# Scattering rows to per-expert regions inside the attention loop of a two-layer attention and mixture-of-experts kernel

## Chip, core and metric

The kernel runs on one core of a Trainium2 chip. The metric is the device time of one execution in microseconds (us). A second figure, the span, runs from the first to the last instruction that the profiler recorded.

## What is computed

The input x has 4 batches of 1024 tokens with 128 channels. Two blocks follow each other, each with a residual around a layer norm of its result:

```python
x = x + layernorm(attn(layernorm(x)))      # 16 heads of 8 channels, rotary, causal
x = x + layernorm(ffn(layernorm(x)))
# ffn(x): hn = ln1(x); x = x + attention(hn)    (16 heads, not causal)
#         hn2 = ln2(x); idx = argmax(hn2 @ gate_w + gate_b)    (8 experts)
#         return x + relu(hn2 @ w1[idx] + b1[idx]) @ w2[idx] + b2[idx]
```

Only the expert that the gate picks has to be computed for a token, so the tokens are sorted by expert first.

## The kernel before

**Stages.** The program has three: the attention stage, a short sorting stage, and the expert stage. Each ends with a barrier of all engines.

**Attention stage.** It has 8 iterations i (N_IT): batch 0 to 3 of layer 1, then batch 0 to 3 of layer 2 (i = 4 to 7, batch b = i - B). In each, 4 groups g of 4 heads are attended in steps of one 128-key tile by 512 queries; in layer 2 a group has 16 steps, 8 for each half of the queries. A step is four score matmuls (L661), four exponentials on ScalarE (L751) and the weighing with V (L634). After each half ScalarE copies OB to OT (L685). For the next group VectorE takes maxima of scores (L784) from two PSUM slots, which TensorE fills (L559), and which the side matmuls (projections, transposes, logits) use in turn as well.

**What orders the work.** `plan()` writes one list of ticks, one per step, with the items beside it. Every engine walks through the same list and does its own share of each item, in order. `after_attention(i)` and `before_attention(i, stage)` give the steps at which items of the neighbouring iterations are placed: what follows the attention of i lies in iteration i + 1, and for the last iteration in a tail behind the loop. The maxima are spread over the steps of their group by cost, and `VECTOR_COST` holds what the planner charges to VectorE for side items. SP issues nearly all transfers, in the order of the list, and a wait of SP holds up what stands behind it.

**Around the change.** In layer 2, after the attention of a batch, "proj" writes Y (L805), RES becomes x plus attention (L816, L960) and is stored to xa_scratch (L515), "moe" normalises RES to Y, "ht" transposes Y (L602) and ScalarE writes T2 (L715), "lg" makes the logits (L606), VectorE finds the largest and writes the one-hot OH (L859 to L873), and "hn" scales Y on POOL (L949), which is stored to hn_scratch (L518). x1_scratch holds the residual of layer 1. The item "clear" fills sorted_scratch with rows of no token in eight transfers during iteration 4 (L501).

**Sorting stage** (L1029 to L1107). SP loads hn, xa and x1 of all batches back into TOK (L1033, 12 transfers), then the expert weights into W (L1036, 10 transfers). TensorE counts tokens by expert with two matmuls of OH (L1044). VectorE turns the counts into places of a dense order, with each expert rounded up to tiles of 128 rows, and into the table of the expert of each of 40 slots (L1061 to L1094). POOL scatters the 32 token tiles to sorted_scratch with indirect DMAs (L1104).

**Expert stage.** Four rounds of 10 slots run over 128-row tiles of sorted_scratch. SP loads a tile to XS (L1148). VectorE copies the weights of the slot's expert to WS with one copy of 1156 columns (L1181). TensorE transposes (L1272) and multiplies (L1282, L1292), ScalarE applies relu (L1258), VectorE adds and takes statistics (L1188, L1200), POOL computes the reciprocal root in two operations (L1223, L1226) which VectorE's norm waits for (L1192), and POOL scatters the result to the output (L1235). The order on VectorE for a slot is:

```python
pipeline(dve, [(add, 3), (bias, 1), (stats, 3), (fetch, 0), (grouped_in, 3), (norm, 4),
               (aggregate, 3), (finish, 4)], look_up)
```

## Time and profile before

| | us |
|---|---|
| time, median of 3 runs | 1694.66 |
| lowest and highest of them | 1691.27, 1697.32 |
| the profiled execution's own time | 1692.89 |
| its span | 1691.2 |
| attention stage, to the last one-hot copy | 0 to 1512.56 |
| sorting stage, to the first load of sorted rows | 1512.56 to 1570.23 |
| expert stage | 1570.23 to 1691.2 |

The rows name TensorE PE (PEld where it loads weights), VectorE DVE, ScalarE ACT, GpSimd POOL, SyncE SP (SPq: its queue of transfers). The stages follow each other on all engines, so the span is their sum. In the timeline a line is one instruction or several merged ones: start, duration, engine, line, operation, output and inputs with shapes, how many; in brackets the idle time of the engine before it and what ended that.

### The profile page before, as it was taken

What the parts mean: (1) busy time and instruction counts of PE and PEld (TensorE: products, weight loads), DVE (VectorE), ACT (ScalarE), POOL (GpSimd) and SP (SyncE); (2) the same over time, 40 slices, a digit from 0 to 9 for tenths busy, and PEclk for the clock granted to TensorE, in tenths of its full rate; (3) what the DMA queues carried; (4) which work ended last, traced back from release to release, by engine and by line L of the source; (5) the groups of instructions that cost most, each with busy time, mean ns of one, the idle gap of its engine ahead of it and who ended that gap; (6) DMA issues with size and microseconds to landing.
All of it is one profiled execution on the core that took longest, in us unless ns stands there. A gap on an engine that the chain in (4) does not pass through costs nothing. (4 is left out here: it accounts for less than half of the span.)

```text
span 1691.2 us, 25756 instructions
## 1 busy us (share of the span) xinstructions
PE 1365.6 (81%) x9453; PEld 638.6 (38%) x9453; DVE 1164.7 (69%) x1750; ACT 975.0 (58%) x2016; POOL 520.0 (31%) x696
## 2 busy tenths in 40 slices
PE   2389979888987988889998899988999999720775
PEld 1144444444443443333333333333333333220675
DVE  4467766875776577868897788867888887030575
ACT  0045665664565564567776677756777777600443
POOL 2224233424445251422004130222300030017587
PEclk9579999998998998899999999999999999955898
DMA  2231221312232231223132221012212000039331
GB/s 78 85 91 64 78 75 55 115 58 72 92 101 66 67 99 51 77 86 140 35 132 90 77 89 39 29 50 88 78 39 66 28 26 16 28 109 352 101 99 49
DMA packets 66121, 133.96 MB, mean 79 GB/s; under 512 B 7643, under 2 KB 42878, under 8 KB 61616
## 3 DMA queue, kind: packets, MB, share of 16 engines
q1 hardware_dynamic: 62672, 123.95, 23.7%
q0 software_dynamic: 3328, 8.41, 1.4%
q8 instruction: 74, 1.21, 0.3%
q14 instruction: 47, 0.39, 0.1%
HBM read 80.28 MB, written 59.28 MB: 83 GB/s over the span
## 5 line engine op out<-in xcount | busy, mean ns | idle before, releaser
L784 DVE TENSOR_REDUCE NM<-slot 128x2 f32<-128x1024 f32 (+2 forms) x896 | 953.5, 1106 | 277.4 <-PE slot L559 174.6
L751 ACT ACTIVATE PT<-stb 128x512 f32<-128x512 f32 x1664 | 863.7, 582 | 435.9 <-PE stb L661 434.0
L661 PE MATMUL stb<-QALL,KALL 64*128 64x512 f32 (+3 forms) x1792 | 587.8, 429 | 9.9 <-ACT PT L751 8.8
L559 PE MATMUL slot<-KALL,QALL 62*128 62x512 f32 (+3 forms) x1792 | 469.9, 461 | 119.5 <-DVE NM L784 88.1
L634 PE MATMUL OB<-PT,VG 128*32 128x512 f32 (+3 forms) x3584 | 447.7, 579 | 14.6 <-POOL PT L942 13.9
L661 PEld LDWEIGHTS stb<-QALL,KALL 64*128 64x128 f32 x1792 | 281.9, 191 | 305.6 <-ACT PT L751 238.1
L559 PEld LDWEIGHTS slot<-KALL,QALL 62*128 62x128 f32 x1792 | 209.8, 192 | 345.4 <-DVE NM L784 223.3
L903 POOL TENSOR_SCALAR NMP<-NM 128x16 fp32r<-128x16 f32 x64 | 13.1, 205 | 523.0 <-DVE NM L792 362.5
L942 POOL TENSOR_SCALAR_AFFINE_SELECT PT<-PT 128x512 f32<-128x512 f32 x128 | 79.7, 638 | 221.7 <-ACT PT L751 221.7
L634 PEld LDWEIGHTS OB<-PT,VG 128*32 128x32 f32 x3584 | 75.1, 110 | 142.6 <-issue 115.6
L566 PE MATMUL slot<-MASKS,IDB 64*128 64x128 bf16 (+1 forms) x1024 | 88.2, 218 | 0.0
L1258 ACT ACTIVATE MID<-pH,WS 128x128 f32<-128x128 f32 x160 | 45.8, 369 | 50.1 <-PE pH L1282 50.1
L1181 DVE COPY WS<-W 128x1156 f32 x40 | 30.1, 752 | 49.4 <-issue 49.4
L964 POOL TENSOR_SCALAR rstd<-mv 128x8 f32<-128x8 f32 x20 | 5.1, 254 | 186.4 <-DVE mv L835 186.4
L1282 PE MATMUL pH<-XTS,WS 128*128 128x128 f32 x320 | 47.5, 295 | 17.9 <-ACT XTS L1249 8.5
L1272 PE MATMUL pX<-CONST,XS 128*128 128x128 f32 x40 | 11.8, 294 | 57.0 <-DMA XS<-sorted_scratch 56.9
L702 ACT COPY NMT<-slot 32x128 f32<-32x128 f32 x64 | 15.7, 246 | 71.2 <-PE slot L575 71.1
L903 POOL TENSOR_SCALAR parts<-T 128x1024 fp32r<-128x1024 f32 x14 | 14.7, 1048 | 121.3 <-DMA q_scratch<-parts 91.5
L592 PE MATMUL slot<-XT,CONST 128*128 128x512 f32 x96 | 50.4, 655 | 1.1 <-ACT XT L724 1.1
L1282 PEld LDWEIGHTS pH<-XTS,WS 128*128 128x128 f32 x320 | 42.0, 204 | 23.1 <-ACT XTS L1249 11.1
L566 PEld LDWEIGHTS slot<-MASKS,IDB 64*128 64x128 bf16 x1024 | 41.2, 101 | 16.5 <-issue 7.6
L1249 ACT COPY XTS<-pX 128x128 f32<-128x128 f32 x40 | 11.2, 280 | 61.6 <-PE pX L1272 61.6
(113 smaller groups left out, 936.5 us busy)
## 6 DMA issues: line engine op xcount, KB each, us to landing
KALL<-k_scratch SPq DMA_DIRECT2D x64, 256.0 KB
QALL<-q_scratch SPq DMA_DIRECT2D x128, 128.0 KB
heads_scratch<-OT SPq DMA_DIRECT2D x32, 512.0 KB, 2.8
q_scratch<-parts SPq DMA_DIRECT2D x32, 256.0 KB
sorted_scratch<-in_no_token SPq DMA_DIRECT2D x8, 962.5 KB
XS<-sorted_scratch SPq DMA_DIRECT2D x40, 192.5 KB, 2.4
k_scratch<-parts SPq DMA_DIRECT2D x14, 512.0 KB
NUM<-heads_scratch SPq DMA_DIRECT2D x8, 512.0 KB, 5.1
```

The source lines that it names most:

```text
L559: last = nc.tensor.matmul(slot(it)[:, HALF * s:HALF * s + keys], QALL[lo:lo + MROW, g, qt // 4, pp, qt % 4 * P:(qt % 4 + 1) * P], KALL[lo: ...
L566: last = nc.tensor.matmul(slot(it)[:, HALF * s + at + skip:HALF * s + at + P], IDB2[lo:lo + RG, n], MASKS[lo:lo + RG, 0, n, skip:], start= ...
L592: last = nc.tensor.matmul(o[:, c:c + HALF], wgt[f"{name}{layer}"], XT[:, c:c + HALF], start=True, stop=True)
L634: done = nc.tensor.matmul(OB[32 * j:32 * j + 32, off:HALF], VG[g][:, kt, j, :], PT[:, n % 2, j, at:at + HALF - off], start=first and p == ...
L661: last = nc.tensor.matmul(o[:, col:col + HALF - off], KALL[lo:lo + KROWS, g, pp, kt * P:(kt + 1) * P], QALL[lo:lo + KROWS, g, half, pp, of ...
L751: nc.scalar.activation(PT[:, n % 2, j, 0:width_of(pieces)], stb[:, m % 3, 0:width_of(pieces)], ACT.Exp, scale=SCALE).then_inc(exp_done[n % ...
L784: emptied(nc.vector.tensor_reduce(NM[:, half, c // HALF, at::8], slot(it)[:].rearrange("p (s k) -> p s k", s=2)[:, :, 0:keys], AX.X, ALU.m ...
L903: return nc.gpsimd.tensor_scalar(dst, src, 1.0, 0.0, ALU.mult, ALU.add)
L942: last = nc.gpsimd.affine_select(cols, cols, [[0, HG], [1, P]], ALU.is_ge, 0.0, base=0, channel_multiplier=-1)
L1181: nc.vector.tensor_copy(WS[:, u % DEEP, :], W[:, bass.ds(experts[u], 1), :].rearrange("p o w -> p (o w)"))\
L1258: last = nc.scalar.activation(MID[:, u % 2, f * P:(f + 1) * P], pH[:, u % 2, f * P:(f + 1) * P], ACT.Relu, bias=WS[:, u % DEEP, at:at + 1])
L1282: last = nc.tensor.matmul(pH[:, u % 2, f * P:(f + 1) * P], WS[:, u % DEEP, f * P:(f + 1) * P], XTS[:, u % 2, :], start=True, stop=True)
```

## The change

**Regions.** sorted_scratch gets a region of CAP = 4224 rows for each expert, and one tile of no-token rows behind them. A token's row is the region's running end, kept in `base`, plus its rank in the batch. So a batch can be placed without the counts of later ones.

**In the loop.** TOK now holds one batch: hn, x plus attention, x1 and the token number side by side, and Y, RES and X1 are views of it with a row pitch of 385 elements. A new item "count" (step 43, charged with 4000) makes the two count matmuls for one batch in a PSUM slot and the places on VectorE. Eight items "scatter" (steps 46 to 53) issue one indirect DMA each on POOL. xa_scratch and hn_scratch go, and with them their stores; X1 is loaded beside RES. The eight clears become one small transfer.

**At the end.** The item "assign" writes 128 rows of no token behind the end of each region: SP reads each end from SBUF to a register and issues a transfer. VectorE works out the expert and the first row of each slot. The loads of the expert stage read that row from `row_of`.

**Weights.** W1, W2 and WB lie where groups 0 to 2 of QALL and KALL were, and are loaded in the last iteration, at steps 36 and 52. The copy to WS is three copies of 512, 512 and 132 columns. The sorting stage is gone.

KRB and KRR become views of T1 and T2, for which the start waits for the row fills.

```diff
--- before.py
+++ after.py
...
-CLEARS = 8
+CAP = B * T + P
+NF = F // P
...
-    return first + [(26, ("add", i)), (28, ("out", i, "res")), (28, ("stats", i, "moe")), (31, ("norm", i, "moe")),
-                    (35, ("side", i, "ht")), (35, ("hn", i)), (39, ("side", i, "lg")), (40, ("out", i, "hn"))]
+    return first + [(26, ("add", i)), (28, ("stats", i, "moe")), (31, ("norm", i, "moe")), (35, ("side", i, "ht")),
+                    (35, ("hn", i)), (39, ("side", i, "lg")), (43, ("side", i, "count"))] + \
+        [(46 + t, ("scatter", i, t)) for t in range(NT)]
...
         if i == B:
-            for n in range(CLEARS):
-                side.setdefault(len(steps) * (1 + n // 4 * 2) + 7 + n % 4 * 2, []).append(("clear", i, n))
+            side.setdefault(len(steps) + 7, []).append(("clear", i))
+        if i == N_IT - 1:
+            side.setdefault(2 * len(steps) + 4, []).append(("weights", i, 0))
+            side.setdefault(3 * len(steps) + 4, []).append(("weights", i, 1))
...
-    return ticks + [(None, [it]) for it in tail]
+    return ticks + [(None, [it]) for it in tail + [("assign", N_IT - 1)]]
...
-    sorted_d = scratch("sorted_scratch", [SLOTS * P, ROW], F32)
+    sorted_d = scratch("sorted_scratch", [E * CAP + P, ROW], F32)
...
-        Y = sb("Y", [P, NT, C])
-        RES = sb("RES", [P, NT, C])
+        TOK = sb("TOK", [P, NT, ROW])
+        Y, RES, X1, IDC = (TOK[:, :, a:b] for a, b in ((0, C), (C, 2 * C), (2 * C, 3 * C), (3 * C, ROW)))
...
+        WQ = sb("WQ", [P, G * 2 * 2 * HALF], F32, stay)
+        WK = sb("WK", [P, G * 2 * T], F32, stay)
+        W1 = WQ[:, 0:E * F].rearrange("p (e f) -> p e f", e=E)
+        W2 = WK[:, 0:E * F].rearrange("p (e f) -> p e f", e=E)
+        WB = WK[:, E * F:E * (F + C + NF)].rearrange("p (e f) -> p e f", e=E)
...
-                            sp.wait_ge(res_out, 16 * i)
                         hv = heads_d.rearrange("g (j r) t -> (g j) r t", j=HG)
                         sp.dma_start(DEN[:], hv[:, D, :].rearrange("h (t q) -> h t q", q=P)).then_inc(den_in, 16)
                         sp.dma_start(NUM[:], hv[:, 0:D, :]).then_inc(num_in, 16)
+                        if i:
+                            sp.wait_ge(res_out, 16 * min(i, B))
                         if i >= B:
                             sp.wait_ge(xn_out, 16 * (i - B + 1))
                             if i > B:
-                                sp.wait_ge(norm_done, norms[i - 1, "moe"] + 1)
-                        sp.dma_start(RES[:], x_t[i] if i < B else xn_d[i - B]).then_inc(res_in, 16)
+                                sp.wait_ge(s_sorted, 16 * NT * (i - B))
+                            sp.dma_start(X1, x1_d[i - B]).then_inc(x1_in, 16)
+                        sp.dma_start(RES, x_t[i] if i < B else xn_d[i - B]).then_inc(res_in, 16)
...
-                        v = sorted_d.rearrange("(n s p) c -> n s (p c)", n=CLEARS, p=P)[it[2]]
-                        sp.dma_start(v, no_token.rearrange("p c -> (p c)").unsqueeze(0)
-                                     .to_broadcast([SLOTS // CLEARS, P * ROW])).then_inc(s_cleared, 16)
+                        sp.dma_start(sorted_d[E * CAP:], no_token).then_inc(s_cleared, 16)
+                    elif kind == "weights":
+                        half = it[2]
+                        sp.wait_ge(av_done, steps_before[i, half + 1] + per_group[i])
+                        if half == 0:
+                            sp.dma_start(W1, w1.rearrange("e c f -> c e f")).then_inc(w_in, 16)
+                            for e in range(E):
+                                sp.dma_start(W2[:, e, :].rearrange("p (f c) -> p f c", f=NF),
+                                             w2[e].rearrange("(f p) c -> p f c", f=NF)).then_inc(w_in, 16)
+                        else:
+                            sp.dma_start(WB[:, :, 0:C], b2.unsqueeze(0).to_broadcast([P, E, C])).then_inc(w_in, 16)
+                    elif kind == "assign":
+
+                        sp.wait_ge(assigned, 1)
+                        for e in range(E):
+                            at = sp.value_load(basei[0:1, e:e + 1], min_val=0, max_val=E * CAP - P)
+                            sp.dma_start(sorted_d[bass.ds(at, P), :], no_token).then_inc(s_filled, 16)
...
-                        sp.dma_start(x1_d[i] if i < B else xa_d[i - B], RES[:]).then_inc(res_out, 16)
-                    elif kind == "out" and it[2] == "hn":
-                        sp.wait_ge(hn_done, i - B + 1)
-                        sp.dma_start(hn_d[i - B], Y[:]).then_inc(hn_out, 16)
+                        sp.dma_start(x1_d[i], RES).then_inc(res_out, 16)
...
-                sp.wait_ge(res_out, 16 * N_IT)
-                sp.wait_ge(hn_out, 16 * B)
+                sp.wait_ge(w_in, 16 * (E + 2))
+                sp.wait_ge(s_cleared, 16)
+                sp.wait_ge(s_filled, 16 * E)
+                sp.wait_ge(s_sorted, 16 * B * NT)
...
+                    elif name == "count":
+                        pe.wait_ge(s_before, 32)
+                        pe.wait_ge(oh_done, i - B + 1)
+                        for n in range(2):
+                            last = nc.tensor.matmul(o[:, n * NT * E:(n + 1) * NT * E], BF[:, n, :], OH[:, i - B],
+                                                    start=True, stop=True)
...
+                    elif kind == "side" and it[2] == "count":
...
+                        link(nc.vector.tensor_copy(cnt[:], cnt_v))
+                        for e in range(E):
+                            last = nc.vector.tensor_tensor_scan(upto[:, :, e], ones[:], cnt[:, :, e], 0.0, ALU.mult, ALU.add)
+                        link(last)
+                        link(nc.vector.tensor_tensor(place[:], upto[:], cnt[:], ALU.subtract))
+                        emptied(nc.vector.tensor_tensor(place[:], before_v, place[:], ALU.add), it)
...
+                        link(nc.vector.tensor_reduce(spot[:], place[:], AX.X, ALU.add))
+                        if b:
+
+                            dve.wait_ge(s_sorted, 16 * NT * b)
+                        dve.wait_ge(s_before, 32)
+                        nc.vector.tensor_copy(IDC.bitcast(U32), IDS[:, b * NT:(b + 1) * NT].unsqueeze(2))
+                        nc.vector.tensor_copy(spoti[:, b * NT:(b + 1) * NT], spot[:]).then_inc(placed, 1)
+                        link(nc.vector.tensor_tensor(base[:], base[:], upto[:, NT - 1, :], ALU.add))
+                    elif kind == "assign":
+
+                        nc.vector.tensor_copy(basei[:], base[:]).then_inc(assigned, 1)
...
+                        link(nc.vector.tensor_copy(row_of[:], tile_of[:]))
...
+                    elif kind == "scatter":
+                        t = it[2]
+                        if t == 0:
+                            pool.wait_ge(hn_done, i - B + 1)
+                            pool.wait_ge(res_done, i + 1)
+                            pool.wait_ge(x1_in, 16 * (i - B + 1))
+                            pool.wait_ge(placed, i - B + 1)
+                        n = (i - B) * NT + t
+                        nc.gpsimd.indirect_dma_start(
+                            out=sorted_d, out_offset=bass.IndirectOffsetOnAxis(ap=spoti[:, n:n + 1], axis=0),
+                            in_=TOK[:, t, :], in_offset=None).then_inc(s_sorted, 16)
...
-        w_loads = [(W[:, :, 0:F], w1.rearrange("e c f -> c e f"))]
-        w_loads += [(W[:, e, F:2 * F].rearrange("p (f c) -> p f c", f=NF), w2[e].rearrange("(f p) c -> p f c", f=NF))
-                    for e in range(E)]
-        w_loads += [(W[:, :, 2 * F:2 * F + C], b2.unsqueeze(0).to_broadcast([P, E, C]))]
...
-                for b in range(B):
-                    for n, src in enumerate((hn_d, xa_d, x1_d)):
-                        sp.dma_start(TOK[:, b * NT:(b + 1) * NT, n * C:(n + 1) * C], src[b])\
-                            .then_inc(s_tokens[b], 16)
-                for dst, src in w_loads:
-                    sp.dma_start(dst, src).then_inc(w_in, 16)
...
-                pool.wait_ge(placed, 1)
-                pool.wait_ge(s_cleared, 16 * CLEARS)
-                for t in range(B * NT):
-                    if t % NT == 0:
-
-                        pool.wait_ge(s_tokens[t // NT], 16 * 3)
-                    nc.gpsimd.indirect_dma_start(
-                        out=sorted_d, out_offset=bass.IndirectOffsetOnAxis(ap=spoti[:, t:t + 1], axis=0),
-                        in_=TOK[:, t, :], in_offset=None).then_inc(s_sorted, 16)
-                pool.wait_ge(s_sorted, 16 * B * NT)
-        end_iteration()
-
...
-                    sp.dma_start(XS[:, u, :], sorted_v[i][:, u, :]).then_inc(xs_in[u], 16)
+                    at = sp.value_load(row_of[0:1, bass.ds(i * PER + u, 1)], min_val=0, max_val=E * CAP)
+                    sp.dma_start(XS[:, u, :], sorted_d[bass.ds(at, P), :]).then_inc(xs_in[u], 16)
...
-                    nc.vector.tensor_copy(WS[:, u % DEEP, :],
-                                          W[:, bass.ds(experts[u], 1), :].rearrange("p o w -> p (o w)"))\
-                        .then_inc(fetched, 1)
+                    at = 0
+                    for src in (W1, W2, WB):
+                        width = src.shape[2]
+                        last = nc.vector.tensor_copy(WS[:, u % DEEP, at:at + width],
+                                                     src[:, bass.ds(experts[u], 1), :].rearrange("p o w -> p (o w)"))
+                        at += width
+                    last.then_inc(fetched, 1)
```

How the order of instructions moves, at three places. On VectorE, the maxima around the one-hot copy of batch 0 in iteration 5, before (NM: maxima, LG: logits, OH: one-hot):

```order
L859 TENSOR_TENSOR LG<-slot,BIAS 128x64
L864 MAX top<-LG 128x8 x8
L867 MAX_INDEX pos<-top,LG 128x8 x8
L869 CAST pos8f<-pos 128x64
L870 TENSOR_TENSOR OHB<-pos8f,CONST 128x64
L873 COPY OH<-OHB 128x64
L784 TENSOR_REDUCE NM<-slot 128x2
L792 TENSOR_TENSOR NM<-NM 128x16
L784 TENSOR_REDUCE NM<-slot 128x2 x16
```

and with the change, from that one-hot copy on:

```order
L933 COPY OH<-OHB 128x64
L844 TENSOR_REDUCE NM<-slot 128x2 x7
L939 COPY cnt<-slot 128x64
L941 SCALAR_TENSOR_TENSOR upto<-ones,cnt 128x8 x8
L943 TENSOR_TENSOR place<-upto,cnt 128x64
L944 TENSOR_TENSOR place<-slot,place 128x64
L946 TENSOR_TENSOR place<-place,base 128x64
L949 TENSOR_TENSOR place<-place,OH 128x64
L951 TENSOR_REDUCE spot<-place 128x8
L956 COPY TOK<-IDS 128x8
L957 CAST spoti<-spot 128x8
L958 TENSOR_TENSOR base<-base,upto 128x8
```

Between the one-hot copy and the end of the group, ten rows of counting and placing are put in after seven maxima, and nine maxima follow them.

On POOL, from the scaling of Y (TOK) of batch 0 in iteration 5, before (VG: values of a group, NMP: the split maxima of a group):

```order
L949 TENSOR_TENSOR Y<-Y,BIAS 128x1024 x2
L927 COPY VG<-VST 128x32x8
L903 TENSOR_SCALAR NMP<-NM 128x2x8
L920 TENSOR_TENSOR NMP<-NM,NMP 128x2x8
L903 TENSOR_SCALAR NMP<-NM 128x2x8
L920 TENSOR_TENSOR NMP<-NM,NMP 128x2x8
```

and with the change:

```order
L1064 TENSOR_TENSOR TOK<-TOK,BIAS 128x8x128 x2
L1042 COPY VG<-VST 128x32x8
L1018 TENSOR_SCALAR NMP<-NM 128x2x8
L1035 TENSOR_TENSOR NMP<-NM,NMP 128x2x8
L1077 DMA sorted_scratch<-TOK,spoti 33920x385 x2
L1018 TENSOR_SCALAR NMP<-NM 128x2x8
L1035 TENSOR_TENSOR NMP<-NM,NMP 128x2x8
L1077 DMA sorted_scratch<-TOK,spoti 33920x385 x4
L1042 COPY VG<-VST 128x32x8
L1077 DMA sorted_scratch<-TOK,spoti 33920x385 x2
```

The eight scatters stand two ahead of a split, four ahead of a copy of values and two behind it.

On the SP queue, from the third group of the last iteration into the tail, before (QALL<-NMT: the rows of maxima that a half of scores reads):

```order
L518 DMA hn_scratch<-Y 128x1024
L488 DMA QALL<-NMT 2x8x128 x4
L466 DMA heads_scratch<-OT 128x1024 x2
L476 DMA DEN<-heads_scratch 128x1x128
L477 DMA NUM<-heads_scratch 128x1x1024
L482 DMA RES<-xn_scratch 128x1024
L509 DMA rec_scratch<-DEN 128x128
L511 DMA REC<-rec_scratch 128x1x1024
L515 DMA xa_scratch<-RES 128x1024
L518 DMA hn_scratch<-Y 128x1024
```

and with the change:

```order
L539 DMA WQ<-in_w 128x8x512
L541 DMA WK<-in_w 128x4x128 x8
L522 DMA QALL<-NMT 2x8x128 x4
L498 DMA heads_scratch<-OT 128x1024
L544 DMA WK<-in_b 128x8x128
L498 DMA heads_scratch<-OT 128x1024
L507 DMA DEN<-heads_scratch 128x1x128
L508 DMA NUM<-heads_scratch 128x1x1024
L515 DMA TOK<-x_scratch 128x8x128
L516 DMA TOK<-xn_scratch 128x8x128
L557 DMA rec_scratch<-DEN 128x128
L559 DMA REC<-rec_scratch 128x1x1024
```

The nine weight loads stand ahead of four row copies, X1 stands ahead of RES, and the two stores of the loop's end (xa, hn) are gone.

## Rows read from the trace of the kernel before

**Rows 1.** The page: busy time over the whole span.
```profile
PE 1365.6 (81%) x9453; PEld 638.6 (38%) x9453; DVE 1164.7 (69%) x1750; ACT 975.0 (58%) x2016; POOL 520.0 (31%) x696
```

**Rows 2.** Stretches: us, PE, PEld, DVE, ACT, POOL busy, clock, DMA share, GB/s.
```profile
1270.00:1292.00 22.00, 21.89 (x134) 8.05 (x137) 19.23 (x18) 17.31 (x36) 0.43 (x2) 1.00 0.01 2
...
1520.00:1540.00 20.00, 0.00 (x0) 0.00 (x0) 2.65 (x10) 0.00 (x0) 13.32 (x14) 0.50 1.14 327
```

**Rows 3.** Timeline of ScalarE: the copies of OB, one at the end of each half.
```profile
1200.02 0.59 ACT L685 COPY OT<-OB 128x512 f32<-128x512 f32 x1
...
1226.09 0.59 ACT L685 COPY OT<-OB 128x512 f32<-128x512 f32 x1
...
1249.38 0.59 ACT L685 COPY OT<-OB 128x512 f32<-128x512 f32 x1
...
1271.22 0.59 ACT L685 COPY OT<-OB 128x512 f32<-128x512 f32 x1
```

**Rows 4.** Timeline between attention and experts: start, duration, engine, line, operation.
```profile
1506.13 3.56 PE L606 MATMUL slot<-CONST,T 128*128 128x8 f32 x16 [1.39 <-ACT T L715]
...
1509.72 0.23 DVE L859 TENSOR_TENSOR LG<-slot,BIAS 128x64 f32<-128x64 f32 x1 [7.07 <-PE slot L606]
...
1512.37 0.19 DVE L873 COPY OH<-OHB 128x64 f32<-128x64 f32 x1
...
1522.72 1.23 POOL L1104 DMA_INDIRECT sorted_scratch<-TOK,spoti  x1 [13.12 <-DMA TOK<-x_scratch]
...
1535.04 20.77 SPq L1036 DMA_DIRECT2D W<-in_w  x9
...
1562.24 0.96 POOL L1104 DMA_INDIRECT sorted_scratch<-TOK,spoti  x1 [0.30 <-issue]
1570.23 4.61 SPq L1148 DMA_DIRECT2D XS<-sorted_scratch  x10
```

**Rows 5.** Waits of the SP queue over the whole span: us, times, longest.
```profile
SPq L1028 <- DMA W<-in_b: 8.1, 1, 8.1
```

**Rows 6.** The scatters of L1104 by source line: time from issue to landing.
```profile
DMA to landing us min/median/max: 4.2/6.5/7.0
```

**Rows 7.** Timeline of the first expert tiles, VectorE and POOL.
```profile
1581.62 0.75 DVE L1181 COPY WS<-W 128x1156 f32 x1
...
1583.03 0.20 POOL L1223 TENSOR_TENSOR rstd<-mv,epsilon 128x1 f32<-128x1 f32 x1 [1.54 <-DVE YS L1212]
...
1583.52 0.74 DVE L1181 COPY WS<-W 128x1156 f32 x1
...
1588.10 0.75 DVE L1181 COPY WS<-W 128x1156 f32 x1
...
1589.63 0.34 DVE L1192 TENSOR_SCALAR YS<-YS,mv,rstd 128x128 f32<-128x128 f32 x1 [0.78 <-POOL rstd L1226]
...
1590.79 0.83 POOL L1223 TENSOR_TENSOR rstd<-mv,epsilon 128x1 f32<-128x1 f32 x1
...
1590.84 0.75 DVE L1181 COPY WS<-W 128x1156 f32 x1
```

**Rows 8.** Groups of VectorE instructions by form: busy us, mean ns.
```profile
L1065 DVE TENSOR_TENSOR_SCAN upto<-ones,cnt 128x32 f32<-128x32 f32 x8 | 1.1, 212 | 0.0
...
L1089 DVE TENSOR_REDUCE owner<-passed 128x40 f32<-128x280 f32 x1 | 0.4, 445 | 0.0
```

**Rows 9.** The register loads of L1167 on VectorE: ns min/median/max.
```profile
L1167 DVEq FUSED_REGOPS  x10: 78/190/216, 1570.9 to 1651.5; - x10
L1167 DVEq TENSOR_LOAD <-packed x8: 299/310/562, 1570.3 to 1651.1; - x8
```

**Rows 10.** Instructions on sorted_scratch: ns min/median/max of the clears.
```profile
L501 SPq DMA_DIRECT2D sorted_scratch<-in_no_token x8: 742/804/2461, 754.0 to 868.5; - x8
```

**Rows 11.** Groups of POOL instructions by form: busy us, mean ns.
```profile
L1226 POOL TENSOR_TENSOR rstd<-rstd,halfneg 128x1 f32<-128x1 f32 x40 | 28.8, 720 | 3.1
...
L1223 POOL TENSOR_TENSOR rstd<-mv,epsilon 128x1 f32<-128x1 f32 x40 | 21.0, 524 | 23.6 <-DVE mv L1200 17.4 <-DVE YS L1212 4.8 <-issue 0.2
```

166 lines of the change are left out of this document (78 added, 88 removed).

## The prediction

> **What bounds the kernel now.** I read the page first, then the stretches, then the timeline where a stretch is empty. Over the span TensorE is 81% busy and VectorE 69% [rows 1], but that average covers three programs in one. In attention, half of a head group is 8 steps and ends with the copy of OB; a half with no side work takes 21.8 us, with TensorE busy 21.89 of 22 [rows 2, 3]: TensorE bounds it. Between attention and the experts lies an empty part. From 1520 to 1540 us TensorE and ScalarE do nothing, VectorE 2.65 us, POOL 13.32, and the DMA engines are full at 327 GB/s [rows 2]. The timeline says what it is [rows 4]: the last one-hot copy ends at 1512.56, then come a barrier, a count and the places, and 32 scatters on POOL, the first at 1522.72, the last at 1562.24, 39.52/31 = 1.275 us apart, while SP issues 6 MB of token loads and 4.5 MB of weights. The first load of sorted rows starts at 1570.23. So **57.67 us** (1512.56 to 1570.23) are spent between the last logits and the first expert tile. The weights do not end it: all but one of their issues are over at 1555.8, and SP waits 8.1 us more for their landing, to about 1565 [rows 4, 5], whereas a scatter lands 6.5 us after its start in the median [rows 6], the last one at about 1568.7, and 1.5 us of barrier follow. Last, in the expert stage a tile takes 2.74 us (the copies at 1588.10 and 1590.84), bound by POOL and by what blocks it [rows 7].
>
> **The change, part by part.**
>
> *1. The gap (the gain).* What stays between the last one-hot copy and the first load is the last batch alone. Four TensorE passes of 64 columns, priced with the 16 small ones of the logits (3.56/16 = 0.22 each [rows 4]), 0.9, and 0.3 of waits: 1.2 us. Then VectorE's chain until places and IDs are ready: four operations on 64 columns at 0.23 plus 0.03 between them (1.0); the count's copy and the reduction at 0.2 (0.5); eight scans, 0.21 each with 32 columns and overlapping, so some 0.1 apart with 8 (0.8); two small copies (0.3): 2.6 us [rows 4, 8]. POOL's start 0.2. Seven more scatters at 1.275 and the first one's extra 0.3: 9.2 us to the start of the last. Its landing took 4.2 us at least and 6.5 in the median [rows 6]; with no weights and tokens in the queues I take 5.3, and 1.6 of barrier. Sum 20.1 us (19.0 to 21.3), so **-37.6 us** (-36.4 to -38.7).
>
> Two things run beside it and are costed at nothing. The VectorE chain that assigns the slots, 22 small operations at about 0.2 and four longer ones at 0.45, some 6.5 us, lies under 9.2 us of scatters. SP's eight fills each read a register from SBUF (on VectorE 0.31 + 0.19 [rows 9]) and issue a copy of a kind whose issue took 0.80 in the median for the old clears [rows 10]: 8 x 1.32 = 10.6 from about 4.2 us on, plus 3 of landing, 17.8, under the last scatter's landing at 18.5. That cover is thin: every 0.1 us more per fill adds 0.8 behind it. The Trainium skill, DMA: Bandwidth & Descriptors, "Latency and other measured facts", gives a floor of about 600 ns for such a register load; an estimate by it is 0.6 us more for the eight, still covered, and the trace's VectorE rows lie below that figure.
>
> *2. The first XS load* waits for its own register load: +0.5. The nine behind it need about 1.0 us each instead of 0.46 (4.61/10 [rows 4]), less than the 1.9 us at which the first tiles are consumed (copies at 1581.62 and 1583.52 [rows 7]).
>
> *3. The attention tail.* SP puts the 512 KB load of X1 ahead of RES, and the small store of rec_scratch, on which REC and then AT wait, queues behind both. At the 327 GB/s of full queues [rows 2] 512 KB are 1.6 us: **+1.6** (0 if the transfers share, 3.2 if 512-byte runs halve the rate).
>
> *4. Count and scatter under attention*, for batches 0 to 2. Per batch VectorE gets 2.6 us and TensorE four passes (0.45 at the full clock), in one more use of a PSUM slot, between maxima whose slots TensorE waits for. The nearest rows are the two halves up to 1249.38, which hold the transposes, ScalarE's copy of them and the logits with their 2.84 us chain (1509.72 to 1512.56 in the tail [rows 4]) and take 26.07 and 23.29 us, 5.7 more than two bare ones [rows 3], for 24 passes and two slot uses. Half of that, 2.9, is the upper price; TensorE's own 0.45 is the lower. I take 2.0, nearer to the upper since the VectorE chain is as long and only the passes are fewer: x3 = **+6.0** (1.4 to 8.6; a gain is excluded, since nothing leaves VectorE or TensorE there). POOL's scatters cost nothing: a bare half has it busy 0.43 of 22 us [rows 2], two of them (2.5 us) stand ahead of a split that waits for later maxima anyway, and without that cover the 2.5 us would fall on the row transposes that TensorE waits for.
>
> *5. Weights.* SP waits at step 36 of the last iteration for a point that TensorE passed at step 32, so nothing queues for the wait. Its nine issues, 20.8 us against full queues [rows 4], stand ahead of the row copies of the last group; those rows are read twelve steps later, 33 us at 2.73 a step: covered by 12 us, and if it were not, every us would be paid.
>
> *6. Clears, hn and xa traffic:* no instruction of the loop waits for it. Zero.
>
> *7. The expert stage.* VectorE's copy of the weights was one operation, 0.75 us for 1156 columns; now it is three (512, 512, 132), back to back about 0.90. First the rows: POOL's L1223 takes 0.20 when free and 0.83 when the copy starts 0.05 behind it, ending with the copy [rows 7]; its mean over 40 is 0.524, so some 20 tiles are blocked in this way [rows 11]. With short copies L1223 could finish after the first and L1226 (0.57) after the third: 0.95 + 0.57 = 1.52 instead of 0.83 + 0.08 + 0.57 = 1.48, and 0.05 a tile over 34 tiles is **+1.7**. The ends: -19 if POOL is never blocked (the two means less 0.20 and 0.57, times 40), +21 if two register computations of 0.19 [rows 9] also stand between the copies (0.52 x 40). The Trainium skill, SBUF — State Buffer, "Who interferes with whom", says that such a copy holds the ports it shares with GpSimd for the whole instruction and that the other side blocks fully; the 0.83 agrees with that. By that rule three copies are three locks, and the tile's time stays near the value that the rows gave.
>
> **Sum:** -37.6 + 0.5 + 1.6 + 6.0 + 1.7 = -27.8. The profiled execution's own time is 1692.89 (span 1691.2), so 1665.1 us. The median of the three runs, 1694.66, is 1.8 above it, which I do not add.
>
> **The rivals.**
> - *POOL slips free of the copies.* For it: the early tiles ran at 1.9 us, with L1223 at 0.20 [rows 7]. Against: the pattern locks itself, since the copy starts 1.2 us after a norm that waited for POOL. At most -19 instead of +1.7: 1644.4. Chance 0.10.
> - *The three copies pay for their register work.* For it: three computed addresses a tile where there was one. Against: VectorE idles 0.78 us ahead of its norm [rows 7], and the addresses can be worked out while a copy runs. +21 instead of +1.7: 1684.4. Chance 0.10.
> - *The fills end last.* At 2.46 us an issue, the longest clear of the trace [rows 10], eight take 23.8 us and land 12 us behind the scatters: 1677. Chance 0.11. In this case the change does less than it says, for a new serial chain takes the place of the old one.
> - *Slower: SP's register load paces the experts.* Each of the 40 XS loads now stands behind a wait, a register load and a computed address. Ten tiles are in flight, so nothing shows until SP needs more than 2.74 us a tile; from there it is 40 times the excess. At 3.6 us a tile that is +34: 1699. Against it: 0.5 and an issue of 0.46 [rows 4, 9] make 1 us. Chance 0.04.
>
> **How the numbers follow.** The forecast, 1665.1, with 1658 to 1674 from the ends of terms 1 to 4, has 0.62. The rivals have 0.35 together, and 0.03 is for no change: within 0.3%, about what a measurement of this kernel can tell from none. The range of 8 in 10 takes in the forecast, the fills and the nearer halves of the two expert cases: 1651 to 1681. Faster by over 0.3%: 0.93; within: 0.03; slower: 0.04.
>
> **What would show it.** From the last one-hot copy to the first XS load about 20 us, with eight scatters in it and their landing as its last event; REC landing 1.6 later after the last OB copy; the two halves with logits and count 51.4 us together instead of 49.4, bare ones still 21.8; the pace of tiles near 2.74. The prediction is wrong if fills land after the scatters, if a half of the last iteration is stretched by waiting for rows, or if the pace of tiles moves by more than 0.2.

## The result and the profile after

The changed kernel takes 1646.62 us (median of 4 runs, 1644.74 to 1651.05), the kernel before in the same session 1695.99 (1691.27 to 1697.98): ratio 0.9717, 95% interval 0.9687 to 0.9746. That is 49 us less. The prediction said 1665.1 with a range of 1651 to 1681: the direction was right, the size was missed by 18 us, and the measured time lies under the range. The profiled execution took 1647.89 us of its own time, with a span of 1646.1 us where the one before had 1691.2.

The line of the page that answers to [rows 1]:

```profile
PE 1362.4 (83%) x9465; PEld 636.8 (39%) x9465; DVE 1177.6 (72%) x1894; ACT 975.4 (59%) x2016; POOL 506.9 (31%) x696
```

TensorE's work has hardly changed and VectorE got 144 instructions more. POOL is busy 13 us less with the same 696 instructions; that is the first sign of what the prediction missed.

The span is best cut at four events that both traces have: the last copy of OB, the end of the one-hot copy OH, the issue of the first load of sorted rows, and the end.

| stretch | before | after | difference | forecast |
|---|---|---|---|---|
| start to last copy of OB | 1473.64 | 1474.38 | +0.7 | +6.0 |
| to the end of OH (tail) | 38.92 | 41.20 | +2.3 | +1.6 |
| to the first XS load (gap) | 57.67 | 21.98 | -35.7 | -37.6 + 0.5 |
| to the end (expert stage) | 120.97 | 108.54 | -12.4 | +1.7 |
| sum | 1691.2 | 1646.1 | -45.1 | -27.8 |

The gap, in the timeline of the changed kernel (start, duration, engine, line, operation); it answers to [rows 4]:

```profile
1515.39 0.19 DVE L933 COPY OH<-OHB 128x64 f32<-128x64 f32 x1
...
1515.73 1.08 PE L659 MATMUL slot<-OH,BF 128*128 128x64 f32 x4 [3.02 <-DVE OH L933]
...
1519.27 0.17 DVE L957 CAST spoti<-spot 128x8 uint32<-128x8 f32 x1
...
1520.25 1.11 POOL L1077 DMA_INDIRECT sorted_scratch<-TOK,spoti  x1 [7.97 <-DVE spoti L957]
...
1520.76 11.14 SPq L550 DMA_DIRECT2D sorted_scratch<-in_no_token  x8
...
1529.25 0.96 POOL L1077 DMA_INDIRECT sorted_scratch<-TOK,spoti  x1 [0.30 <-issue]
1537.56 3.69 SPq L1167 DMA_DIRECT2D XS<-sorted_scratch  x4
```

From OH at 1515.58 to the places at 1519.44 are 3.9 us (forecast 3.8), to the first scatter 0.8 (0.2), to the last one's start 9.0 (9.2), to the first XS load 8.3 (6.9 + 0.5). The fills are issued until 1531.90, 1.7 us longer than the last scatter's own issue at 1530.21. Their register loads, and the waits of SP behind the last issue:

```profile
L549 SPq TENSOR_LOAD <-basei x8: 264/352/765, 1519.7 to 1530.6; - x8
...
SPq L586 <- DMA sorted_scratch<-in_no_token: 3.1, 1, 3.1
```

The first register load starts at 1519.7, so the eight fills take 12.2 us, 1.52 each. SP waits 3.1 us more for their landing, to 1535.0, and then no longer for the scatters.

One tile in the steady part of the expert stage, POOL and VectorE of the changed kernel; it answers to [rows 7]:

```profile
1568.56 1.03 POOL L1258 DMA_INDIRECT out_dram<-YS,XS  x1
...
1569.63 0.20 POOL L1246 TENSOR_TENSOR rstd<-mv,epsilon 128x1 f32<-128x1 f32 x1
...
1569.77 0.41 DVE L1203 COPY WS<-WQ 128x512 f32 x1
...
1569.91 0.77 POOL L1249 TENSOR_TENSOR rstd<-rstd,halfneg 128x1 f32<-128x1 f32 x1
...
1570.09 0.55 DVE L1203 COPY WS<-WK 128x512 f32 x2
...
1570.80 1.03 POOL L1258 DMA_INDIRECT out_dram<-YS,XS  x1
```

A tile now takes 1570.80 - 1568.56 = 2.24 us; before it took 2.73 (scatters 1589.72 and 1592.45 in its timeline). Read it by who runs beside whom. The epsilon step (L1246, before L1223) starts 0.14 us ahead of the first copy and takes 0.20, as it does alone: it is not held, though its end lies 0.06 into the copy. The power step (L1249, before L1226) runs beside all three copies and takes 0.77, 0.20 more than the 0.57 that it needs alone; it ends at 1570.68, 0.04 behind the last copy. In the kernel before it was the other way round: the epsilon step stood under the whole copy for 0.83 [rows 7], and the power step ran with nothing beside it. The groups by form show it over all 40 tiles (busy us, mean ns), to be held against [rows 11]:

```profile
L1249 POOL TENSOR_TENSOR rstd<-rstd,halfneg 128x1 f32<-128x1 f32 x40 | 29.4, 734 | 3.1
...
L1246 POOL TENSOR_TENSOR rstd<-mv,epsilon 128x1 f32<-128x1 f32 x40 | 8.2, 206 | 24.8 <-DVE mv L1223 18.4 <-DVE YS L1235 5.3
```

21.0 us became 8.2: 12.8 us on the epsilon step, and the stage is 12.4 us shorter.

### The profile page after: what moved, and what is told of

The parts are those of the page before. It is cut to its first block and busy times, and to the rows that moved or that the text cites. A ratio compares the mean times of both kernels' runs of the same rounds, so it can differ in the third digit from the quotient of the medians.

```text
span 1646.1 us, 26195 instructions
## 1 busy us (share of the span) xinstructions
PE 1362.4 (83%) x9465; PEld 636.8 (39%) x9465; DVE 1177.6 (72%) x1894; ACT 975.4 (59%) x2016; POOL 506.9 (31%) x696
## 3 DMA queue, kind: packets, MB, share of 16 engines
q8 instruction: 74, 1.21, 0.3%
## 5 line engine op out<-in xcount | busy, mean ns | idle before, releaser
L1077 POOL DMA_INDIRECT sorted_scratch<-TOK,spoti x32 | 31.6, 989 | 67.0 <-DVE spoti L957 40.4
L622 PE MATMUL slot<-CONST,NMP 128*32 128x128 f32 x64 | 18.3, 286 | 31.4 <-DVE NM L844 19.8
L1102 POOL TENSOR_SCALAR TOK<-TOK,mv,rstd 128x128 f32<-128x128 f32 x56 | 43.7, 795 | 0.4
```

The source lines that it names most:

```text
L1102: last = nc.gpsimd.tensor_scalar(norm_dst[which][:, t, :], norm_src[which][:, t, :], mv[:, t, 0:1], rstd[:, t:t + 1], ALU.subtract, ALU.mult)
```

## The experiments

Fifteen kernels ran. A whole run of this kernel moves by several us: in the profiles of the kernels based on the changed one, the last copy of OB comes between 1472.3 and 1484.2 us, and the spread arises in stretches that their edits don't touch. So each edit is judged in its own stretch, with the whole time beside it where it ran in rounds. "Stage" is the time from the issue of the first XS load to the end of the span, and the tile's time is from scatter to scatter.

### 1. Is it the cut of the copy?

`b_three` is the kernel before with the one copy cut in three:

```diff
-                    nc.vector.tensor_copy(WS[:, u % DEEP, :],
-                                          W[:, bass.ds(experts[u], 1), :].rearrange("p o w -> p (o w)"))\
-                        .then_inc(fetched, 1)
+                    for a, z in ((0, F), (F, 2 * F), (2 * F, 2 * F + C + F // P)):
+                        last = nc.vector.tensor_copy(WS[:, u % DEEP, a:z],
+                                                     W[:, bass.ds(experts[u], 1), a:z].rearrange("p o w -> p (o w)"))
+                    last.then_inc(fetched, 1)
```

> The kernel before, with the one 1156-column copy per tile cut in three (512, 512, 132) from the same tile W; nothing else differs. Theory A, the copies: the 12.4 us that the expert stage of the changed kernel is shorter by (120.97 to 108.5 us from the first row load's issue to the end) come from the shorter copies alone, because GpSimd's one-column step L1223 (524 ns in the mean) no longer waits out a 0.75 us copy. Then this run is 12 us faster than before (about 1684, ratio 0.993), and its L1223 falls to about 206 ns in the mean. Rival B, the phase: the stage is shorter because the rows arrive on another schedule (addresses from a register, loads that follow each other more slowly), and the copies cost their own 0.05 us per tile more: then this run is 1 to 2 us slower than before (1698) and L1223 stays near 520 ns.

`a_one` is the changed kernel with the three made one:

```diff
-                    for src in (W1, W2, WB):
...
+                    nc.vector.tensor_copy(WS[:, u % DEEP, :],
+                                          WQ[:, bass.ds(experts[u] * 400, WIDE)]).then_inc(fetched, 1)
```

> The changed kernel with the three copies made one again: 1156 columns in one copy, from one range of WQ. What it reads is not the expert's own weights, so the results of the expert stage are left out; the work and its sizes are the same. Theory A, the copies: the gain of the expert stage is gone, about 1659 us (+12), and GpSimd's L1246 is back near 520 ns in the mean. Rival B, the phase: 1645 us (one copy less to start, 0.05 us a tile), L1246 stays near 206 ns.

Measured: `b_three` 1685.31 us (10 runs), ratio to before 0.9937 (0.991 to 0.9964), some 10.7 us less, stage 109.94 us. `a_one` copies from one range of WQ, which is not the expert's own weights, at the same size: 1662.34 us (4 runs), ratio 0.9786 (0.9723 to 0.9849), stage 121.47 us. The groups of POOL, first of `b_three`:

```profile
L1227 POOL TENSOR_TENSOR rstd<-rstd,halfneg 128x1 f32<-128x1 f32 x40 | 28.0, 699 | 3.1
L1224 POOL TENSOR_TENSOR rstd<-mv,epsilon 128x1 f32<-128x1 f32 x40 | 9.9, 248 | 25.0 <-DVE mv L1201 17.0 <-DVE YS L1213 6.9
```

and of `a_one`:

```profile
L1244 POOL TENSOR_TENSOR rstd<-rstd,halfneg 128x1 f32<-128x1 f32 x40 | 28.1, 703 | 3.1
L1241 POOL TENSOR_TENSOR rstd<-mv,epsilon 128x1 f32<-128x1 f32 x40 | 21.5, 539 | 23.2 <-DVE mv L1218 17.2 <-DVE YS L1230 4.8
```

Theory A holds in both directions: the cut alone takes 11.0 us out of the kernel before, and without it the changed kernel has 12.9 us more. The other things that differ in the stage, the row loads above all, are worth -1.4 us (109.94 to 108.54, three copies) to +0.5 (120.97 to 121.47, one copy). The gain of the expert stage is a side effect: three copies are there only because the weights now lie in three places.

### 2. Which length counts?

`b_long_first` and `b_short_first` are the kernel before with two copies, of 1024 and 132 columns in either order:

```diff
-                    for a, z in ((0, F), (F, 2 * F), (2 * F, 2 * F + C + F // P)):
+                    for a, z in ((0, 2 * F), (2 * F, 2 * F + C + F // P)):      # b_long_first
+                    for a, z in ((2 * F, 2 * F + C + F // P), (0, 2 * F)):      # b_short_first
```

> The kernel before with its one copy cut in two, 1024 columns and then 132. Theory Q, a small GpSimd step that stands beside the copies waits for the end of the one that runs, so the length of the first copy sets its price: 1024 columns end about 0.08 us earlier than 1156 did, L1223 falls from 524 ns in the mean to some 480, and the stage from 121 to 118 us. Rival R, only the phase between the two engines counts and any cut shifts it: the stage falls to about 110 us, as with three copies.

> The kernel before with its one copy cut in two, 132 columns and then 1024. Theory Q: L1223, issued just ahead of the copies, waits out only the short one (0.20 to 0.35 us in all), and L1226, issued 0.28 us later, meets the long one and waits for its end: 0.9 to 1.0 us where it takes 0.57 alone; the two together 1.2 to 1.3 us in place of 1.40, the stage 114 to 118 us. Rival R, the phase alone: about 110 us.

Measured, one run each: stage 118.36 and 109.86 us. A steady tile of `b_long_first`:

```profile
1612.93 0.76 POOL L1224 TENSOR_TENSOR rstd<-mv,epsilon 128x1 f32<-128x1 f32 x1
1612.99 0.81 DVE L1182 COPY WS<-W 128x1024 f32 x2
1613.77 0.57 POOL L1227 TENSOR_TENSOR rstd<-rstd,halfneg 128x1 f32<-128x1 f32 x1
```

and of `b_short_first`:

```profile
1612.91 0.20 POOL L1224 TENSOR_TENSOR rstd<-mv,epsilon 128x1 f32<-128x1 f32 x1
...
1613.17 0.81 DVE L1182 COPY WS<-W 128x132 f32 x2
1613.19 0.83 POOL L1227 TENSOR_TENSOR rstd<-rstd,halfneg 128x1 f32<-128x1 f32 x1
```

With the long copy first (1024 columns, 0.67 long), the epsilon step starts 0.06 us ahead of it as before and ends 0.03 after it: 0.76 in place of 0.83, its mean over 40 tiles 505 ns (480 expected), stage 118.4 as theory Q had it. With the short one first, Q was right on where the power step waits: it ends 0.04 us behind the long copy (1614.02 and 1613.98). But that costs 0.83 us and not 0.9 to 1.0, for most of its 0.57 runs under the copies, and the stage is 109.9 where Q had 114 to 118. Rival R (any cut shifts the phase) fell by `b_long_first`.

The two engines settle into one of two patterns. In the first, the epsilon step starts just ahead of the copies and is held until the first one ends. In the second it starts earlier or the copies come later, it is not held, and only the power step meets the copies and ends with them. The length of the copies does not alone decide the pattern, for one kernel shows both. In the second of the four rounds of `b_three` the steady tiles take 2.23 us, with an epsilon step of 0.20 and a power step of 0.77, as in the changed kernel. In its third round six tiles take 2.47 us each and look like this:

```profile
1625.46 0.49 POOL L1224 TENSOR_TENSOR rstd<-mv,epsilon 128x1 f32<-128x1 f32 x1
...
1625.50 0.88 DVE L1182 COPY WS<-W 128x512 f32 x3
...
1626.03 0.64 POOL L1227 TENSOR_TENSOR rstd<-rstd,halfneg 128x1 f32<-128x1 f32 x1
```

Here the epsilon step starts 0.04 us ahead and is held to the end of the first 512 columns. `b_short_first` has six such tiles too (0.29 and 0.91, 2.54 us a tile). So a first copy of 512 columns makes the first pattern cheaper (2.47 us a tile in place of 2.73), and the second one (2.23) gives as much again. In the changed kernel the epsilon step takes at most 0.27 us in all 40 tiles, so the first pattern does not occur there. What picks the pattern in a round is not shown by a run. The kernel before leaves the second one: from 1629.18 on, four epsilon steps in a row start 0.19, 0.13, 0.11 and 0.04 us ahead of the copy; the first three take 0.20, and the fourth is held again (0.82).

### 3. What in VectorE's work holds POOL?

`a_tt` and `a_reduce` keep the three ranges and values of the changed kernel, and replace the copy by two slower forms:

```diff
-                        last = nc.vector.tensor_copy(WS[...], src[...])
+                        last = nc.vector.tensor_tensor(WS[...], src[...], src[...], ALU.max)     # a_tt
+                        last = nc.vector.tensor_reduce(WS[...], src[...], AX.X, ALU.max)         # a_reduce
```

> The changed kernel with each of the three copies as a two-operand operation (the maximum of the range with itself), which gives the same values at a lower rate: by the 1024-column rows of that kind (1225 ns) some 0.66 us for 512 columns where the copy takes 0.41. Theory C, a copy of this fast form keeps GpSimd's small steps out for as long as it runs, and nothing else does: L1246 takes 0.20 us and L1249 0.57 us in every tile, though VectorE works longer; the tiles then go by VectorE's own work, 1.98 + 0.46 = 2.44 us each, and the stage takes 115 to 117 us. Rival D, any work of VectorE beside them slows GpSimd's steps: L1249 stays at 0.7 us or more.

> The changed kernel with each of the three copies as a reduction over an axis of length one, which gives the same values by a form with one operand and at one column a cycle (about 0.55 us for 512 columns, by the 1024-column reductions of 1106 ns). The run with the maximum of two operands had GpSimd's L1249 wait to the end of the first of them (990 ns, of which 570 its own). Theory K, VectorE keeps GpSimd's small steps waiting with its fast copies and with operations that read two operands from SBUF, and with no others: here L1249 takes 0.57 us in every tile though VectorE works as long as in that run, and the tiles go by VectorE's own work, about 2.45 us each, stage 112 to 117 us. Rival L, every long VectorE operation does: L1249 stays near 900 ns and the stage near 120 us.

Measured, one run each: 1663.35 and 1662.43 us, stage 123.97 us in both. Of `a_tt`:

```profile
1607.61 0.67 DVE L1203 TENSOR_TENSOR WS<-WQ 128x512 f32 x1
1607.73 0.98 POOL L1251 TENSOR_TENSOR rstd<-rstd,halfneg 128x1 f32<-128x1 f32 x1
1608.20 0.89 DVE L1203 TENSOR_TENSOR WS<-WK 128x512 f32 x2
```

and of `a_reduce`:

```profile
1597.65 0.67 DVE L1203 TENSOR_REDUCE WS<-WQ 128x512 f32 x1
1597.66 0.57 POOL L1250 TENSOR_TENSOR rstd<-rstd,halfneg 128x1 f32<-128x1 f32 x1
1598.24 0.87 DVE L1203 TENSOR_REDUCE WS<-WK 128x512 f32 x2
```

The two rows of VectorE have the same lengths; only the form differs. Beside the operation with two operands in SBUF the power step takes 0.98 us, in the mean of 40 tiles 790 ns; beside the reduction 0.57, in the mean 567 ns, which is its time alone. So theory C, that only fast copies hold POOL, fell with `a_tt`, and theory K, which added the operations with two SBUF operands, held in `a_reduce`. Where the power step starts ahead matters too. In the steady tiles of the first two rounds of `a_tt` it starts 0.19 us ahead of the operation, runs on beside it and takes 0.57: it is not held. Beside a copy of the kernel before that began 0.19 us behind it, it was held to the copy's end (0.97 us, from 1599.13). Both stages were longer than forecast (115 to 117 and 112 to 117), because VectorE's own work now paces the tiles: 2.59 us from copy to copy in `a_tt` (1607.61 to 1610.20), not the 2.44 estimated.

The Trainium skill, SBUF — State Buffer, "Who interferes with whom", states just this: copies in the two-port modes and instructions with two SBUF inputs contend with GpSimd, reductions on this chip never do. The three forms here agree with it (0.77, 0.98 and 0.57 us).

### 4. Shorter copies, and a later place for them

`a_six` cuts the two 512-column copies in two again (five copies; `for lo in range(0, width, 256)` around the copy). `a_fetch_last` moves the fetch behind the other stages:

```diff
-                pipeline(dve, [(add, 3), (bias, 1), (stats, 3), (fetch, 0), (grouped_in, 3), (norm, 4),
-                               (aggregate, 3), (finish, 4)], look_up)
+                pipeline(dve, [(add, 3), (bias, 1), (stats, 3), (grouped_in, 3), (norm, 4), (aggregate, 3), (finish, 4),
+                               (fetch, 0)], look_up)
```

> The changed kernel with the 512-column copies cut in two again: five copies per tile, none over 256 columns. Theory A: GpSimd's second small step L1249, 734 ns in the mean where it is 570 alone, still waits out a 0.4 us copy in most tiles; with copies of 0.25 us it falls to about 650 and each tile gains 0.1 us: 1642 us. VectorE pays some 0.1 us a tile more for two further starts and has idle time for it. Rival, VectorE becomes the bound: 1650 us or more, L1249 lower all the same. Rival B, the phase: no change of L1249, 1648 us.

> The changed kernel with the fetch as the last of a tile's eight VectorE stages, behind norm, aggregate and finish, in place of the fourth. Theory A: the copies then run while GpSimd issues its scatter (1.04 us) and not beside its two small steps, L1249 falls to 570 to 600 ns, and the aggregate is issued some 0.9 us earlier in the tile: 2.1 us a tile in place of 2.22, 1640 us. Rival: GpSimd's scatter waits for the copies in its turn (1.04 us becomes 1.3), or TensorE waits for the weights: 1650 us or more.

Measured: `a_six` 1653.18 us (4 runs, ratio to before 0.9714, 0.9655 to 0.9774), `a_fetch_last` 1645.02 (4 runs, 0.9697, 0.964 to 0.9753). Neither can be told from the changed kernel by the whole time. The stages are 106.99 and 107.02 us, each 1.5 us shorter, and the mean of the power step is 636 ns in both. The direction was right, and the gains were smaller than expected: 4 to 5 us were expected of each.

### 5. What paces a tile now?

`a_eps` takes the epsilon step off POOL:

```diff
+                def eps(i, u, first):
+                    dve.wait_ge(measured, i * PER + u + 1)
+                    nc.vector.tensor_scalar(rstd[:, u:u + 1], mv[:, u, 1:2], EPS, None, ALU.add).then_inc(eps_added, 1)
...
-                    pool.wait_ge(measured, i * PER + u + 1)
-                    nc.gpsimd.tensor_tensor(rstd[:, u:u + 1], mv[:, u, 1:2], epsilon[:], ALU.add)\
-                        .then_inc(eps_added, 1)
```

> The changed kernel with the addition of epsilon to a tile's variance on VectorE, as a last stage behind finish, in place of GpSimd's L1246. Theory O, after the change GpSimd's chain of three steps (1.04 + 0.20 + 0.77 us and three gaps, 2.22 us) paces the tiles, with VectorE at 1.98 us close behind: a tile now takes 2.0 to 2.15 us, the stage 103 to 106 us in place of 108.5, and the whole 3 to 5 us less. Rival P, VectorE or TensorE paces them: 2.22 us or more, no gain.

Measured, one run: 1643.02 us, stage 102.46 us, 6.1 less. A tile of it:

```profile
1588.32 1.15 POOL L1259 DMA_INDIRECT out_dram<-YS,XS  x1
...
1589.50 0.81 POOL L1250 TENSOR_TENSOR rstd<-rstd,halfneg 128x1 f32<-128x1 f32 x1
...
1590.37 1.15 POOL L1259 DMA_INDIRECT out_dram<-YS,XS  x1
```

2.05 us a tile, and POOL idles 0.03 and 0.06 us between its steps: theory O. POOL's chain, not VectorE's, paces the tiles after the change.

### 6. The count under attention

`a_cost0` drops the planner's entry for the count (`"lg": 2000, "count": 4000` becomes `"lg": 2000`). `a_count2` repeats the count's copy and scans and adds five subtractions, in the three batches under attention.

> The changed kernel without the entry "count": 4000 in the planner's table of VectorE costs, so that the planner moves no row maxima away from the count; in each of the three iterations one reduction that stood ahead of the logits stands behind them again, and some split steps a row later. Theory M, the count costs only 0.29 us a batch because the planner spread the maxima around it: without the entry the two halves with logits and count (49.6 us together) take 1 to 2.5 us more in each iteration, 3 to 7 us in all. Rival N, VectorE has idle time there in any order (a second pass of the count cost 2.4 us, so the room is then just used up): within 0.5 us of 49.6.

> The changed kernel with a second pass of the count's VectorE chain in the three batches that are counted under attention: the copy, the eight scans and five further subtractions again, about 2.7 us of VectorE work more for each; the fourth batch's count, in the gap, is as it was. Theory E, there is idle time for it: the two halves with the logits and the count, 25.7 + 23.9 us now, take 0 to 0.5 us more in each of the three iterations. Rival F, the prediction's own term: a count is paid in full where it stands, and the +0.3 us per batch that the traces show is luck: the two halves take 2 to 3 us more in each iteration, 6 to 8 us in all.

The halves end with the copy of OB. In the changed kernel, to be held against [rows 3]:

```profile
1197.81 0.59 ACT L743 COPY OT<-OB 128x512 f32<-128x512 f32 x1
1223.47 0.59 ACT L743 COPY OT<-OB 128x512 f32<-128x512 f32 x1
1247.41 0.59 ACT L743 COPY OT<-OB 128x512 f32<-128x512 f32 x1
```

and in `a_cost0`:

```profile
1204.82 0.58 ACT L743 COPY OT<-OB 128x512 f32<-128x512 f32 x1
1230.90 0.59 ACT L743 COPY OT<-OB 128x512 f32<-128x512 f32 x1
1256.49 0.58 ACT L743 COPY OT<-OB 128x512 f32<-128x512 f32 x1
```

The two halves with logits and count take 49.36 us before, 49.60 in the changed kernel, 51.67 without the planner's entry. In the iteration ahead they take 49.31, 49.60 and 51.58, and in the one behind 52.67 without the entry (there the clock fell in the changed kernel's own profile, see 7; `a_fills2`, with the same attention code, has 49.59). With the doubled chain they take 51.98, 51.97 and 52.51. So a count costs 2.3 us a batch where it simply stands (51.58 - 49.31 and 51.67 - 49.36). With the planner's entry, which moves maxima forward so that one reduction fewer follows the logits, 2.0 of these come back and 0.24 to 0.29 us stay: theory M. And the room is then used up: a second chain costs 2.4 to 2.9 us, about what it lasts (2.7): rival F's size, though not its reason.

### 7. The weights, the tail, the fills

In the changed kernel the half in which the weights are loaded takes 28.38 us (from the copy of OB at 1382.01 to that at 1410.39) where it took 26.06 before. It looks like the price of nine loads. Stretches of the changed kernel and then of `a_fills2`, which has the same loads there (us, busy of PE, PEld, DVE, ACT, POOL, granted clock, DMA share, GB/s):

```profile
1405.00:1410.00 5.00, 5.00 (x24) 1.66 (x16) 3.47 (x12) 2.84 (x6) 0.00 (x0) 0.50 0.01 3
```

```profile
1405.00:1410.00 5.00, 5.00 (x38) 2.98 (x41) 4.13 (x31) 3.22 (x7) 0.43 (x2) 1.00 0.01 3
```

The granted clock of TensorE fell to 0.50 for some us; the engine had been busy throughout since 1395 us, and the weights had already landed (3 GB/s). In `a_fills2` it stayed at 1.00 and the half takes 25.67 us; in nine further kernels with the same loads and the same planner it takes 25.62 to 25.68, in `a_best_eps` 28.39. A half without such loads has the same two values: the one with the first batch's logits takes 28.41 us in `a_tt` and 25.64 to 25.68 in the others that keep the planner's entry. So the loads themselves cost nothing where the clock holds; whether they make its fall likelier in this half (2 of 12 executions) is open.

`a_x1_late` issues the last batch's X1 behind REC:

```diff
                         sp.dma_start(REC[:], rec_d.unsqueeze(1).to_broadcast([H, D, T])).then_inc(rec_in, 16)
+                        if i == N_IT - 1:
+                            sp.dma_start(X1, x1_d[i - B]).then_inc(x1_in, 16)
```

> The changed kernel with the last batch's load of X1 issued behind the load of REC, in place of ahead of RES. Theory G, the 2.3 us that the tail is longer by (from the last copy of OB to AT 16.95 us, before 14.67) are that load's, by the queue that it shares with the loads that the tail waits for: AT comes 14.7 us after the last copy of OB again, and the run ends 2.3 us earlier. Rival H, they are not (the store of the reciprocals takes 2.05 us to issue for another reason, the weights' or the row loads' among them): AT stays at 16.5 us or more. Against both: the scatters of the last batch may now wait for X1; they start 30 us later, so they should not.

The tail of the changed kernel on the SP queue, and the multiplication that waits for it:

```profile
1478.96 0.55 SPq L515 DMA_DIRECT2D TOK<-x_scratch  x1
1479.56 0.67 SPq L516 DMA_DIRECT2D TOK<-xn_scratch  x1
1480.84 2.05 SPq L557 DMA_DIRECT2D rec_scratch<-DEN  x1
...
1491.33 1.23 DVE L871 TENSOR_TENSOR AT<-NUM,REC 128x1024 f32<-128x1024 f32 x1 [10.52 <-DMA REC<-rec_scratch]
```

and of `a_x1_late`:

```profile
1478.76 0.34 SPq L558 DMA_DIRECT2D rec_scratch<-DEN  x1
...
1487.81 1.23 DVE L874 TENSOR_TENSOR AT<-NUM,REC 128x1024 f32<-128x1024 f32 x1 [9.08 <-DMA REC<-rec_scratch]
```

With X1 in front, even the issue of the small store takes 2.05 us instead of 0.34. AT starts 16.95 us after the last copy of OB (1474.38), before 14.67, without X1 in front 15.47 (1487.81 - 1472.34). The two later kernels with this edit have the same 1.4 to 2.0 us less in the tail. So 1.5 of the 2.3 us are X1's. Theory G had all of them, but part of the 2.3 is the spread of the kernel before: the three kernels built on it have 14.93 to 15.26 us where its own profile has 14.67 (mean of the four 15.0), the ten with X1 in front 16.67 to 16.99 (16.85), the three with X1 late 15.02 to 15.58 (15.4). In these means the change costs 1.9 us, X1 1.5 of them, and the other 0.4 can't be told from the spread. RES, which now lands in rows of TOK, was not tried apart.

`a_fills2` gives ScalarE's queue four of the eight fills:

```diff
-                        for e in range(E):
+                        for e in range(E // 2):                                  # SyncE
...
+                            for e in range(E // 2, E):                           # ScalarE
+                                at = act.value_load(basei[0:1, e:e + 1], min_val=0, max_val=E * CAP - P)
+                                nc.scalar.dma_start(sorted_d[bass.ds(at, P), :], no_token).then_inc(s_filled, 16)
```

> The changed kernel with four of the eight fills issued by ScalarE's queue, beside the other four on SyncE's. Theory I, the fills end last in the gap: the last of them is issued at 1531.4 and lands about 4 us later, the last scatter is issued at 1529.25; with four in each queue the fills are out 5.5 us earlier, and the gap from the end of OH to the first row load (21.98 us) shortens by 1 to 2.5 us, to where the last scatter's landing ends it. Rival J, the scatters' landing ends it now: no change, 22 us.

```profile
1521.39 4.72 ACTq L758 DMA_DIRECT2D sorted_scratch<-in_no_token  x4
1521.48 5.76 SPq L550 DMA_DIRECT2D sorted_scratch<-in_no_token  x4
...
1529.96 0.96 POOL L1081 DMA_INDIRECT sorted_scratch<-TOK,spoti  x1 [0.30 <-issue]
1536.78 2.58 SPq L1171 DMA_DIRECT2D XS<-sorted_scratch  x3
```

SP's waits there:

```profile
SPq L586 <- DMA sorted_scratch<-in_no_token: 5.7, 1, 5.7
...
SPq L587 <- DMA sorted_scratch<-TOK,spoti: 0.8, 1, 0.8
```

The gap is 20.47 us (1516.31 to 1536.78) in place of 21.98. From the last scatter's start to the XS load it takes 6.8 us, in the changed kernel 8.3. With the fills on two queues SP waits last for the scatters, where the changed kernel did not wait for them at all: the fills ended last there, theory I. The gap moves by half a us between runs (21.30 to 22.40 over ten kernels without the edit, 20.47 to 21.38 over the three with it), so the edit is worth about 1 us.

### 8. Edits together

`a_best_fl` joins the copies of at most 256 columns, the fetch in last place, the late X1 and the fills on two queues. `a_best_eps` joins the epsilon step on VectorE, the late X1 and the fills on two queues.

> Four edits together that each shortened its own stretch: copies of at most 256 columns (stage 108.5 to 107.0 us), the fetch as the last stage (107.0), X1 behind REC in the tail (1.5 us less), four of the eight fills on ScalarE's queue (1.3 us less). The first two both shorten what L1249 waits, so they should add only in part: stage 106 us. Together 4 to 5 us below the changed kernel: 1642 us, ratio to before 0.968. Rival: with the fetch last, the smaller copies delay the aggregate of no tile but start their own wait (GpSimd's scatter): stage 108 us, 1644 us.

> The changed kernel with three of the edits: the addition of epsilon on VectorE (stage 108.5 to 102.5 us), X1 behind REC in the tail (1.5 us), four of the eight fills on ScalarE's queue (1.3 us). They lie in three different stretches, so they should add in full: 8.8 us below the changed kernel, 1638 us, ratio to before 0.9665. Rival: the stage's gain was luck of one run: 1644 us.

Measured: `a_best_fl` 1651.04 us (6 runs), ratio 0.9743 (0.971 to 0.9776), with a stage of 111.26 us: two edits that each shortened the stage by 1.5 us lengthen it by 2.7 together. The rival had the direction. In its trace most tiles of the last two rounds take 2.36 us, with an epsilon step of 0.31 and a power step of 0.71 that both start beside the copies (636 ns in the mean for the power step with either edit alone); why the two edits land there together is open. `a_best_eps` 1641.09 us (6 runs), ratio 0.9662 (0.9634 to 0.969), stage 102.0 us: the fastest kernel here. The changed kernel has 0.9717, so by the ratios it is 9 us faster than that, as expected (8.8), and by the medians of two sessions 5.5. In its profile the stage gave 6.5 us, the tail 1.4 and the gap (21.38 us) 0.6.

## Why the prediction was wrong, step by step

**1. The gap** (-37.6): right in its parts, 1.4 us short together with term 2. The chain to the places was sized to 0.1 us and the scatters to 0.2. The step that failed is "covered, but thin": the fills started when expected (4.1 us behind OH, 4.2 forecast) but took 1.52 us each, not 1.32, and 3.2 to 4.6 us to land, not 3, and so they ended last, by 1 to 1.5 us. The text named this as the rival "the fills end last" and as a sign of being wrong; it occurred, at an eighth of the rival's 12 us. A chain of covered work whose margin is 0.7 us should have entered the sum with half its spread. The Trainium skill, DMA: Bandwidth & Descriptors, "Latency and other measured facts", gives a floor of about 600 ns for a register load; the eight on SP took 264, 352 and 765 ns (least, median, longest), so the trace lies mostly below it. The prediction's estimate of 0.6 us more by that floor set it against load and computation together (0.31 + 0.19); against the load alone it would be 8 x 0.29 = 2.3 us, and the fills would no longer have been covered. In the trace load and computation took about what was assumed (0.35 and 0.15 in the median), and the rest of the 1.52 is the issue (0.53) and the steps between.

**2. The first XS load** (+0.5): inside the 8.3 us above, in the right size: 6.8 us without the fills where the terms for landing, barrier and register load had 7.4.

**3. The tail** (+1.6): 2.3 in the two profiles, 1.9 between the means of the kernels with either order. The mechanism was right, and the 1.5 us shown to be X1's are close to the term.

**4. The count under attention** (+6.0): 0.24 to 0.29 us a batch, so 0.8, and 5.2 us of the forecast were too many. This step failed, and in an instructive way: 2.3 us a batch, and 51.6 and 51.7 us for the two halves where the text had 51.4, are what the kernel shows without the planner's new entry. The prediction priced the count as an insertion into a fixed order and left out that its charge of 4000 in the planner's table re-orders the maxima around it. The sentence that nothing leaves TensorE or VectorE there was true, and did not exclude that the order improves: the half with the logits takes 0.4 us less than before.

**5 and 6. Weights, clears, hn and xa**: zero was right for the weight loads; the 28.38 us half is a fall of the clock. The clears and the hn and xa transfers were not tested apart.

**7. The expert stage** (+1.7): -12.4 measured. This is the step that put the time outside the range, 14.1 of the 17.3 us between forecast and the profiled span's change. The text said that "L1223 could finish after the first and L1226 (0.57) after the third", that is, that both steps are held by the copies. The step that failed is the sum 0.95 + 0.57 = 1.52: it puts all of the power step behind the third copy. The runs showed that this step runs under the copies. In the changed kernel the epsilon step is not held in any of the 40 tiles, the power step is held for 0.20 us, and the two take 1.05 us from the start of the one to the end of the other. Even where the old pattern stays with three copies, in the third round of `b_three`, they take 1.21 us and not 1.52 (0.49 and 0.64). The general mechanism (a copy holds POOL's small steps) was right; the new arrangement of the two engines was reasoned out from the old one. The argument against the rival, "the pattern locks itself", held for one copy of 1156 columns and for one of 1024 (`b_long_first`), but the changed kernel never falls into the old pattern, and `b_three` in one round of four. The early tiles in [rows 7] that ran at 1.9 us showed that the other pattern exists. With two patterns in the trace, 0.10 for "slips free" was far too little, and the range should have reached its 1644.4. That the measured 1646.62 lies next to this figure is in part luck: POOL is still held by 0.20 us a tile, so that rival's -19 came out as -12.4, and most of the difference was made up by the count, which cost 5.2 us less than forecast.

The four stretches (+0.7, +2.3, -35.7, -12.4) add up to the whole difference of the spans, but the first of them is not the count's 0.8 us alone. When iteration 4 ends, ahead of the first count, the changed kernel's profile is 4.75 us ahead (880.18 and 884.93), and from there to the last copy of OB it loses 5.5. The same point lies between 878.1 and 890.6 us in the kernels built on the changed one, whose code up to there is the same. So that the stretch shows +0.7 is the outcome of such drifts as well, among them the 2.7 us of the clock in section 7.

## What to carry to other kernels

When a change cuts an instruction or moves it against another engine, do not carry the old pattern of a loop over: two engines that hold each other settle into one of several patterns, and the trace's first iterations can show the others, as they did here. Price each pattern by which step is held, since a short step held is lost time and a long one may run under its cover. And where an order is planned from a table of costs, a new entry in it is a part of the change with a price of its own: here it gave back 2.0 us a batch, of the 2.3 that the work behind it costs.

## What the hardware showed beyond that

- In the tiles of the first pattern a POOL step that started 0.03 to 0.06 us ahead of a VectorE copy was still held to the copy's end plus 0.03 or 0.04 (0.83, 0.76 and 0.49 us beside 1156, 1024 and 512 columns, for a step of 0.20): being first did not help it. Started 0.12 to 0.14 us ahead it took 0.20. The lead alone does not decide it: at 1623.31 in `b_three` the step started 0.05 us ahead and took 0.18.
- With copies of 512 columns the next step, started 0.14 us into the first of them, took 0.77, of which 0.57 is its own, and ended 0.04 us behind the last of the three.
- Between two forms of the same length (0.67 us each), one with two SBUF operands and one with a single operand, POOL's step differed by 0.41 us.
- The issue of a small store on the SP queue took 2.05 us with three 512 KB loads issued just ahead of it (NUM, X1, RES), and 0.34 with two (NUM, RES).
- The same half of attention code takes 25.67 us where the granted clock holds and up to 28.4 where it falls, at places that change from run to run.
